# Two PSUM banks instead of one for the first twelve projected tiles of a fused attention block

### Which function is being tuned?

```python
x = L0_attn_x                                   # (8, 1024, 512)
xn = layernorm(x)
# attention on xn, 16 heads of 64:
q = (layernorm(xn) * norm_g + norm_b) @ Wq
k, v = split(xn @ Wkv)
k, v = concat(null_k, k), concat(null_v, v)     # two null rows a head
q = l2norm(q) * q_scale ; k = l2norm(k) * k_scale
sim = q @ k.T * 8 + slope[h] * -abs(j - i)      # causal mask
out = softmax(sim) @ v  ->  (8, 1024, 1024) @ Wout
x = x + out + ffn_branch(xn)
```

### Which lines change?

The projections of tiles 0 to 11 go alternately to bank 4 (even tiles) and to bank 3 (odd tiles), the second bank of `AV`. Such a tile waits for the reads of the tile before the last one only; from tile 12 on, all tiles use bank 4 and wait for all reads of the tile before, as they did. The first use of `AV` for values now waits until the twelve tiles have been read. All slot tables stay.

```diff
+TWO_PJ = 12
...
-        SB, AV, PJ = PS[:, 0:2, :], PS[:, 2:4, 0:264], PS[:, 4, 0:WC]
+        SB, AV = PS[:, 0:2, :], PS[:, 2:4, 0:264]
...
+        def pj(i):
+
+            return PS[:, 3 if i < TWO_PJ and i % 2 else 4, 0:WC]
...
-                    e.activation(QKB[:, g % 3, t % 2, 0:128], PJ[:, 0:128], ACT.Copy).then_inc(s_kvev, 1)
+                    e.activation(QKB[:, g % 3, t % 2, 0:128], pj(i)[:, 0:128], ACT.Copy).then_inc(s_kvev, 1)
...
-                    e.tensor_tensor(QKB[:, g % 3, t % 2, 128:260], PJ[:, 128:260], BQF[:, u % NP, :], ALU.add).then_inc(s_qb, 1)
+                    e.tensor_tensor(QKB[:, g % 3, t % 2, 128:260], pj(i)[:, 128:260], BQF[:, u % NP, :], ALU.add).then_inc(s_qb, 1)
...
-                    if i:
-                        w.wait_ge(s_kvev, 2 * i)
-                        w.wait_ge(s_qb, i)
-                        w.wait_ge(s_vl, i)
-                e.matmul(PJ, XT[:, k, xs], WH[:, k, p, :], start=k == 0, stop=False)
+                    old = i - 1 if i < TWO_PJ else i
+                    if old > 0:
+                        w.wait_ge(s_kvev, 2 * old)
+                        w.wait_ge(s_qb, old)
+                        w.wait_ge(s_vl, old)
+                e.matmul(pj(i), XT[:, k, xs], WH[:, k, p, :], start=k == 0, stop=False)
...
                     w.wait_ge(s_vn, 1)
-                    w.wait_ge(s_on, 2 * u + qc)
+                    if u or qc:
+                        w.wait_ge(s_on, 2 * u + qc)
+                    else:
+                        w.wait_ge(s_kvev, 2 * TWO_PJ)
+                        w.wait_ge(s_qb, TWO_PJ)
+                        w.wait_ge(s_vl, TWO_PJ)
```

More of the change, by code:

```diff
@@ L556, in _ @@
                         w.wait_ge(s_nsc, g - 2)
-                    e.activation(QKB[:, g % 3, t % 2, 0:128], PJ[:, 0:128], ACT.Copy).then_inc(s_kvev, 1)
+                    e.activation(QKB[:, g % 3, t % 2, 0:128], pj(i)[:, 0:128], ACT.Copy).then_inc(s_kvev, 1)
                     if i >= NV20:
                         w.wait_ge(s_av, NS * ((i - NV20) // NT) + 4 + min((i - NV20) % NT, 6))
-                    e.activation(V[:, i % NV20, :, 0:64], PJ[:, 260:388].rearrange("p (j c) -> p j c", j=2),
+                    e.activation(V[:, i % NV20, :, 0:64], pj(i)[:, 260:388].rearrange("p (j c) -> p j c", j=2),
                                  ACT.Copy, scale=VSC[:, b % 2, 1, t:t + 1]).then_inc(s_kvev, 1)
@@ L1038, in _ @@
                         w.wait_ge(s_nsc, g - 2)
-                    e.tensor_tensor(QKB[:, g % 3, t % 2, 128:260], PJ[:, 128:260], BQF[:, u % NP, :], ALU.add).then_inc(s_qb, 1)
+                    e.tensor_tensor(QKB[:, g % 3, t % 2, 128:260], pj(i)[:, 128:260], BQF[:, u % NP, :], ALU.add).then_inc(s_qb, 1)
                     e.scalar_tensor_tensor(
-                        out=V[:, i % NV20, :, 72:136], in0=PJ[:, 260:388].rearrange("p (j c) -> p j c", j=2),
+                        out=V[:, i % NV20, :, 72:136], in0=pj(i)[:, 260:388].rearrange("p (j c) -> p j c", j=2),
                         scalar=VSC[:, b % 2, 1, t:t + 1], in1=V[:, i % NV20, :, 0:64], op0=ALU.mult,
@@ L1223, in proj @@
                         w.wait_ge(s_spl, 28)
-                    if i:
-                        w.wait_ge(s_kvev, 2 * i)
-                        w.wait_ge(s_qb, i)
-                        w.wait_ge(s_vl, i)
-                e.matmul(PJ, XT[:, k, xs], WH[:, k, p, :], start=k == 0, stop=False)
-                e.matmul(PJ, XT[:, k, xs], WL[:, k, p, :], start=False, stop=False)
-                ins = e.matmul(PJ, XT[:, 4 + k, xs], WH[:, k, p, :], start=False, stop=k == KC - 1)
+                    old = i - 1 if i < TWO_PJ else i
[4 more added lines that the diff above has]
+                e.matmul(pj(i), XT[:, k, xs], WH[:, k, p, :], start=k == 0, stop=False)
+                e.matmul(pj(i), XT[:, k, xs], WL[:, k, p, :], start=False, stop=False)
+                ins = e.matmul(pj(i), XT[:, 4 + k, xs], WH[:, k, p, :], start=False, stop=k == KC - 1)
                 if k == KC - 1:
```

### What does the profiler show before the change?

How to read it: one execution, slowest core, us unless ns; L and a number is a source line. 1 busy time by engine, 2 the same in 40 slices (tenths; PEclk the granted TensorE clock), 3 DMA queues, 4 the chain that set the end, 5 groups by cost and what they waited for, 6 DMA issues and landing times. The chain is left out here.

```text
span 2791.3 us, 84780 instructions
## 1 busy us (share of the span) xinstructions
PE 2646.4 (95%) x31631; PEld 1570.5 (56%) x31631; DVE 2555.2 (92%) x6760; ACT 2132.3 (76%) x3385; POOL 2174.8 (78%) x2438
## 2 busy tenths in 40 slices
PE   5689999999999999999999999999999999999997
PEld 3355555555555555555655555555555555555554
DVE  7799999999999999999989999999999999899996
ACT  5477787777777788777877778877777777777775
POOL 6696878877788687977879778897778868798663
PEclk7899999999999999999999999999999999999999
DMA  5222354423533244434443235433354333542222
GB/s 185 42 49 52 72 102 87 82 64 71 95 104 69 61 75 92 108 60 67 89 89 95 52 75 101 86 88 59 69 102 97 69 69 69 89 103 55 50 50 65
DMA packets 629574, 220.17 MB, mean 79 GB/s; under 512 B 593584, under 2 KB 595632, under 8 KB 629168
## 3 DMA queue, kind: packets, MB, share of 16 engines
q1 hardware_dynamic: 627696, 214.67, 37.4%
q10 hardware_dynamic: 1472, 0.09, 0.0%
HBM read 55.23 MB, written 16.78 MB: 26 GB/s over the span
## 5 line engine op out<-in xcount | busy, mean ns | idle before, releaser
L1027 DVE CUSTOM_DVE_ANT_0 PS<-PS,STR 128x512 f32<-128x512 f32 (+3 forms) x1536 | 822.3, 580 | 82.1 <-PE PS L1275 72.9
L589 ACT ACTIVATE AR<-PS,SC 128x1024 f32<-128x1024 f32 (+1 forms) x640 | 653.6, 1021 | 164.8 <-PE PS L1286 100.4
L1228 PE MATMUL PS<-WH,XT 128*128 128x388 f16 x2048 | 680.2, 332 | 38.2 <-DVE AR L1040 31.4
L1230 PE MATMUL PS<-WH,XT 128*128 128x388 f16 x2048 | 677.9, 331 | 0.0
L1229 PE MATMUL PS<-WL,XT 128*128 128x388 f16 x2048 | 677.4, 331 | 0.0
L593 ACT ACTIVATE AR<-AR 128x1024 f16<-128x1024 f32 (+1 forms) x640 | 621.8, 972 | 20.3
L799 POOL TENSOR_TENSOR RN<-SS,HALF 128x8 f32<-128x8 f32 x256 | 450.4, 1760 | 165.8 <-DVE SS L1112 163.9
L1068 DVE TENSOR_TENSOR AR<-AR 128x768 f16<-128x768 f32 (+1 forms) x448 | 546.6, 1231 | 9.4 <-ACT AR L593 9.0
L1251 PE MATMUL PS<-AR 64*128 64x512 f16 (+3 forms) x4608 | 496.2, 324 | 19.9 <-ACT AR L589 19.4
L1313 PE MATMUL PS<-AR 128*128 128x66 f16 x4608 | 474.4, 196 | 3.2 <-DVE AR L1068 1.9
L1315 PE MATMUL PS<-AR 128*128 128x64 f16 x4608 | 470.3, 192 | 0.0
(11 more groups left out here) (221 smaller groups left out, 5210.8 us busy)
## 6 DMA issues: line engine op xcount, KB each, us to landing
XW<-in_L_attn_x SPq DMA_DIRECT2D x112, 256.0 KB, 3.0
out<-ACC SPq DMA_DIRECT2D x64, 256.0 KB, 2.2
ACC<-in_L_attn_x SPq DMA_DIRECT2D x56, 256.0 KB, 2.9
AR<-QKB SPq DMA_TRANSPOSE x512, 2.5
AR<-in_L_attn_Wkv SPq DMA_DIRECT2D x2, 1536.0 KB, 12.5
ACC<-in_L_attn_x SPq DMA_DIRECT2D x2, 1024.0 KB, 7.3
AR<-in_L_attn_Wout SPq DMA_DIRECT2D x1, 2048.0 KB, 9.3
AR<-CTK SPq DMA_TRANSPOSE x128, 2.4
```

The source lines that it names most:

```text
L589: e.activation(PR[:, n % 2, :, 0:wide], SB[:, :, 0:wide], ACT.Exp, scale=SIG).then_inc(s_p, 1)
L1027: e.tensor_tensor_reduce(out=r[:, 0:n], in0=r[:, 0:n], in1=ST[:, u % 2, h, o:o + n], scale=1.0, scalar=LOW, op0=ALU.add, op1=ALU.max, accu ...
L1228: e.matmul(PJ, XT[:, k, xs], WH[:, k, p, :], start=k == 0, stop=False)
L1230: ins = e.matmul(PJ, XT[:, 4 + k, xs], WH[:, k, p, :], start=False, stop=k == KC - 1)
```

### What were the times without the change?

| | |
|---|---|
| time, median of 3 | 2789.91 us (2785.57 to 2790.7) |
| profiled execution | 2793.3 us, span 2791.3 us |
| mean granted TensorE clock | 0.987 |
| busy in the span | PE 2646.4 (95%), DVE 2555.2 (92%), POOL 2174.8 (78%), ACT 2132.3 (76%) |
| projection matmuls L1228 to L1230 | 3 x 2048, mean 331 to 332 ns |
| idle of PE before L1228 | 38.2 us, 31.4 of it ended by DVE L1040 |

### What was predicted before the run?

The prediction took a loop of latencies through one bank to pace the filling, with no engine full, and TensorE the unchanged steady part. Gain: 15.8 - 4 - 2 = about 10 us, giving 2780 us, range 2772 to 2788.

### Did it help?

Change in run time: -0.32%.

The changed kernel takes 2779.34 us (median of 20, 2772.93 to 2785.63) against 2789.25 us (median of 20, 2781.0 to 2793.52) for the kernel before: 9.9 us less, a ratio of 0.9968 (95% interval 0.996 to 0.9977, that is 6.4 to 11.2 us). Its profiled execution took 2780.61 us, with a span of 2778.6 us. Each ratio here is an estimate from all executions and not the quotient of the two medians; the two differ by up to 0.0007. The trace of the kernel before is of an execution of 2793.3 us, 4 us above its median, and that of the changed kernel of one 1.3 us above, so the two traces lie further apart than the two medians.

What follows compares the result with a forecast made beforehand.

Steps and rivals of the forecast that it cites:

- The bound of 15.8 us by tile 12: Filling, tiles 1 to 12: at most 5.3 us from an earlier tile 2 plus 11.8 - 1.3 us of other waits.
- The 4 us taken off for a full VectorE: Filling, 63 to 112 us: VectorE's 31.4 us must fit into 33 us with its own chain, so 4 us are lost.
- The 2 us loss as the block moves forward: From 128 to 183 us: VectorE and GpSimd near full, the stretch keeps its length and moves forward, losing 2 us.
- The value products: First value block, in the borrowed bank: it waits only for reads that ended long before.
- The rival of the clock and the slots: Filling: clock falls below 0.74, a late set-up step blocks an eviction; gain lost, 3 us cost, 2793; no separate chance given.

### Why was the prediction right in its sum, and where two of its terms were wrong?

The forecast of 2780 us, 10 us below before, met 2779.34 us, 9.9 us below. That it met it to 0.1 of 10 us is luck: the interval of the ratio spans 6.4 to 11.2 us. Its mechanism held; two of its smaller terms had the wrong size or place, and chance filled the gap.

**The main cause.** With one bank, TensorE could begin a tile only when ScalarE and VectorE had read the tile before. A second bank lets a tile be projected while the one before it is read. Up to the 25th tile (tile 24, counted from 0) the waits for a projection bank fell from 31.4 to 17.5 us. With the banks alternating but the old waits put back the kernel took 2790.69 us against 2790.17 before (ratio 0.9995, 0.9985 to 1.0005), with 34.0 us of these waits: the removed waits are the cause, the place of the tiles is not. The Trainium skill, page "PSUM — Partial Sum Buffer", section "Summary: rules for kernel authors", advises for reads of PSUM while a matmul runs to target a different bank and to guard by bank with semaphores. The trace of the changed kernel agrees: it projects tile 3 into bank 3 from 65.4 us on while VectorE reads tile 2 in bank 4 from 66.2 to 66.7 us. With one bank each of the tiles 2 to 11 waited 0.2 to 2.1 us for its release, with two the tiles 3, 4, 8, 9, 10 and 11 wait for none.

**The bound of 15.8 us by tile 12.** It was worked out as 5.3 us for tile 2, which would start where tile 1 had, and 10.5 us for the other waits of tiles 2 to 11. The first part came out exactly at its place: tile 2 started 15.0 us after tile 0 instead of 20.3. It needs the second bank for tile 2 as well. With tile 1 alone in the other bank, tile 2 started at 16.6, and the times were 0.9999 (0.9988 to 1.0009) and 1.0012 (1.0003 to 1.0022) of before, so the head start alone paid nothing. With all twelve tiles in two banks but tile 1 held back until tile 0 was read the time was 0.9985 (0.9972 to 0.9999), between before and the 0.9968 of the whole change. How the 9.9 us divide between the two parts is not settled.

**The 4 us taken off for a full VectorE.** The sum fitted: 11.5 us were gained at tile 12 in the trace, 4.3 less than the bound. The term itself was too small. Of the 10.5 us of waits between tile 2 and tile 12 TensorE's idle time gave back only 3.5 us (from 13.8 to 10.3), 7.0 less than counted. Another 2.6 us came from its matmuls, which took 29.6 us instead of 32.2 by a higher share of the full clock, and that is luck. Against the trace with alternating banks and old waits, whose clock was more like that of the changed kernel, 10.2 us were gained at tile 12. The reason was half right. VectorE did fill up, from 32.2 of 46.0 us to 34.2 of 39.9 between tile 2 and tile 12. But what stood in the way was a chain and not VectorE's sum of work: tiles 5, 6 and 7 still waited 1.8, 0.5 and 0.3 us for a bank, a small transpose waited 2.7 us for a 4.41 us reduction of the set-up, and the rough scores waited 2.0 us instead of 0.3 for the transposes of q and k. With the reduction cut to an eighth of its rows, tile 7 came 3.3 us earlier, but TensorE stood still 10.3 us between tile 2 and tile 12 all the same, since the rough scores then waited 3.7 us for those transposes; the time was no better (0.9976, 0.9965 to 0.9988). With one wait taken out, the next link of the chain held the time.

**The 2 us loss as the block moves forward.** No loss was seen where it was put: from tile 12 to tile 24 the kernel took 69.6 us before and 69.0 after. Of the 12.0 us at tile 24 the trace has 10.8 at the end, so 1.2 us went in the long part behind, for which the forecast had foreseen no change. There the rough scores' wait for VectorE's reads rose from 40.1 to 43.2 us. Three traces with all waits of one bank have 39.7 to 40.1 us there, the six others 40.9 to 44.7. The length of that part follows the wait only loosely: 2607.0 to 2607.7 us in the three, 2608.1 to 2613.8 in five of the six, but 2605.7, the shortest of all, in the trace with sixteen tiles in two banks, with a wait of 41.7 us. So a loss behind tile 24 is not shown to be more than chance, and why an earlier start makes this wait longer was not tried and stays open.

**The value products.** The forecast let the first product with the values wait for reads that had ended long before. The trace agrees: TensorE goes into it at 127.3 us without standing still.

**The rival of the clock and the slots.** The forecast's other side was that the granted clock, 0.74 from 63 to 112 us, would fall as TensorE is packed closer, and that a late set-up step of VectorE would block a read. The clock was 0.81 after. The second happened in part (the 2.7 us behind the reduction) and cost less than the waits gave. The clock takes its two levels in short turns all through the filling, and which tiles fall into which differs between executions of the same order: tile 2 took 3.7 us in the kernel before and 2.1 with alternating banks and old waits. The Trainium skill, page "TensorE: Matmul & The Clock Gate", section "What's actually happening", says that the clock is binary and that the same kernel can measure different numbers of cold matmuls from run to run. The traces agree: their projection matmuls take 0.33 or 0.53 us, but for a few where the level changes, and of the first 144 of them 74 take more than 0.43 us in the kernel before, and 53 with alternating banks and old waits. In the trace the waits up to tile 24 account for 9.8 of the 12.0 us (43.7 against 33.9 us, all causes, tile 0's own left out); the first twelve projections took 37.2 us before and 34.4 after. Since the old waits with alternating banks had 33.9, that part is chance and not the change's.

### What carries over to other kernels?

While this pipeline filled and no engine was full, a buffer that was written only when its last reader was done set the pace, and a bank that lay idle until later was a free second buffer: twelve tiles in a borrowed bank took 9.9 us off 2789. Bound the gain by the waits plus what the first tile can do under the set-up, expect much of it (here 7.0 of the 10.5 us of waits between tile 2 and tile 12) to stay or to turn into waits of the next link, and measure at the end of the run, over many executions: microseconds that one trace is ahead at the end of the filling are not yet gained. With one tile alone in the second bank two traces were 3 to 5 us ahead there and the times showed none of it.

### What did the runs show of the hardware?

The granted clock gives the same work a different timeline in each execution: among nine traces, all with the same 144 projection matmuls in front, the first twelve projections took from 32.6 to 37.2 us, and 35.1 and 34.4 us in two executions of one kernel. The start of the first tile lay between 46.55 and 48.42 us; what moved it was not looked into. A difference of 1 to 3 us in a stretch of two traces can be the clock alone.

Shorter projections do not bring their full length. The trace with alternating banks and old waits had 3.3 us less of them than the trace before and reached tile 24 only 1.25 us earlier, since the waits for a bank were 2.6 us longer (34.0 against 31.4).
